# Attention of a decoder layer on one core: a new order of VectorE's and GpSimd's work, and a new layout of PSUM

### What does this kernel compute?

```python
q = rmsnorm(rope(h @ w_qc @ w_qup)); k = rmsnorm(rope(h @ w_k)); v = h @ w_v
kc, vc = mean of k, v over blocks of 32 tokens               # 2 blocks
sc_raw = q @ kc * scale
pc = softmax([sc_raw masked, sink])                          # compressed branch
comp_out = pc @ vc
ps = softmax(causal scores)                                  # selected branch
sel_out = ps @ v
pw = softmax([causal scores, sink])                          # window branch
sw_out = pw @ v
g = sigmoid(q @ w_gate + b_gate); g = g / max(sum(g), 1e-6)
out = g0 * comp_out + g1 * sel_out + g2 * sw_out
x1 = layernorm(x + (out @ w_out_group @ w_out))
```

### What was edited?

In each tile's work on VectorE:
- The scores' unscaled arguments and the sink stand in one tensor of three columns a head, `u3`; its maximum is one reduction in place of two maxima of pairs, and one subtraction takes the place of two.
- The factor 1/8 goes into the keys' factor `gg`, so that the scaled copy `sc8` and its product on GpSimd fall away.
- The exponentials leave their sums in the denominators' tensor directly (the copy L535 falls away). Denominators are multiplied by the gates' denominators and by the gates' sum, and one reciprocal of 24 columns gives all three weights; another of 24 gives the gates.
- The variance of the layer norm (tile s-8) is written as a tenth column beside the mean squares of tile s-1, and one power on GpSimd serves both; only in the last slots, without new tiles, a power of its own is left.
- The order of the steps is new (see the diff).

On GpSimd mixing is the first step of a slot, the two rotation products are one instruction over the two halves in turned order, then gates, then the power. In PSUM the scores use a ring of three banks, 4 to 6, by halves of tiles: each half waits only for the exponentials of the half three before it, and ScalarE signals after each half. In every third tile the two halves lie in banks 6 and 4, and VectorE reads them in two pieces. Mixed values share bank 2 with the turned queries, mixed weights turned are in bank 7. TensorE projects the output before it turns queries and keys, and the mixed values wait for the copy of the turned queries as well.

```diff
@@ TensorE @@
                 if e.live:
                     e.wait(pe, qT_copied)
                     e.wait(pe, k_means)
-                    e.free(pe, exped, 1)
+                    S, _ = ps_S(e.t)
                     for j in range(2):
-                        nc.tensor.matmul(ps_S[:, j, :], idb[:, :], maskb[:, :], start=True, stop=False,
+                        if 2 * e.t + j >= 3:
+                            pe.wait_ge(exped, 2 * e.t + j - 2)
+                        nc.tensor.matmul(S[:, j, :], idb[:, :], maskb[:, :], start=True, stop=False,
                                          skip_group_check=True)
...
+                if k.live:
+                    k.wait(pe, mT_copied)
+                    k.free(pe, y_added, 1)
+                    before = Tile(at, 1)
+                    if before.live:
+                        before.wait(pe, squared)
                     for c in range(4):
...
+                        last = nc.tensor.matmul(ps_y, mT[:, c, :], wc[:, c, :], start=(c == 0), stop=(c == 3))
+                    last.then_inc(y_done, 1)
                 if d.live:
                     d.wait(pe, roped)
                     d.wait(pe, k_normed)
...
-                if k.live:
-                    k.wait(pe, mT_copied)
...
                     h.free(pe, mT_copied, 1)
+                    if d.live:
+                        d.wait(pe, qT_copied)
@@ ScalarE @@
                     e.free(act, mixed, 4)
-                    for g in range(H):
...
+                    e.free(act, mixing, 2)
+                    _, Sh = ps_S(e.t)
+                    for j in range(2):
+                        for g in range(4 * j, 4 * j + 4):
+                            last = nc.scalar.activation(E[:, e.u4, g, :], Sh[:, j, g % 4, 0:D], ACT.Exp,
+                                                        bias=nb[:, e.u2, g:g + 1], scale=rinv[:, e.u4, g:g + 1],
+                                                        accum_out=den[:, e.u2, g, 1:2])
+                        last.then_inc(exped, 1)
@@ GpSimd, behind the mixing @@
+                if b.live:
+                    b.wait(pool, kq_copied)
+                    b.free(pool, roped, 1)
+                    q = qk[:, b.u4, :, :]
+                    G.tensor_tensor(tb[:, :, :].rearrange("p h (w k) -> p h w k", w=2),
+                                    q[:, :, 0:32].rearrange("p h (w k) -> p h w k", w=2)[:, :, ::-1, :],
+                                    sin[:, :].rearrange("p (w k) -> p w k", w=2).unsqueeze(1).to_broadcast([P, 9, 2, 16]),
+                                    ALU.mult).then_inc(sined, 1)
...
                 if k.live:
                     k.wait(pool, ln_var)
-                    G.tensor_tensor(rs[:, k.u2, :], ve[:, k.u2, :], halfneg[:, 0:1], ALU.pow).then_inc(ln_rstd, 1)
+                if k.live and not b.live:
+                    G.tensor_tensor(rs[:, k.u2:k.u2 + 1], ve[:, :], halfneg[:, 0:1], ALU.pow).then_inc(ln_rstd, 1)
                 if b.live:
                     b.wait(pool, mean_sq)
...
+                    w = 10 if k.live else 9
+                    G.tensor_tensor(rinv[:, b.u4, 0:w], ms[:, b.u2, 0:w], halfneg[:, 0:w],
+                                    ALU.pow).then_inc(inv_rms, 1)
@@ VectorE @@
+                if e.live:
+                    e.wait(dve, scored)
+                    _, Sh = ps_S(e.t)
+                    parts = (slice(0, 1), slice(1, 2)) if e.t % 3 == 1 else (slice(0, 2),)
...
+                    for part in parts:
+                        n_max = n.add(V.tensor_reduce(mx2[:, part, :, 0], Sh[:, part, :, 0:D], AX.X, ALU.max))
...
+                if k.live:
+                    k.wait(dve, y_done)
+                    k.wait_ring(dve, x_in, 16)
+                    k.free(dve, x1_done, 2)
+                    V.tensor_tensor(r[:, k.u2, :], ps_y, xt[:, k.u2, :], ALU.add).then_inc(y_added, 1)
+                if b.live:
+                    b.wait(dve, squared)
+                    n_ss = n.add(V.tensor_reduce(ss[:, :], sq[:, b.u2, :, :], AX.X, ALU.add))
...
+                if d.live:
+                    d.wait(dve, kT_copied)
+                    V.tensor_reduce(KB[:, d.u2, :, :, 64:66],
...
+                    n_mc = n.add(V.tensor_reduce(mc[:, :], u3[:, :, :], AX.X, ALU.max))
...
+                    n_arg = n.add(V.tensor_tensor(arg[:, e.u2, :, 0:3], u3[:, :, :],
+                                                  mc[:, :].unsqueeze(2).to_broadcast([P, H, 3]), ALU.subtract))
+                if b.live:
+                    n.upto(n_ta)
+                    b.wait(dve, sined)
+                    V.tensor_tensor(q[:, :, 0:32], ta[:, :, :], tb[:, :, :], ALU.add).then_inc(roped, 1)
+                if e.live:
+                    n.upto(n_arg)
+                    dve.sem_inc(args, 1)
                 if f.live:
                     f.wait(dve, small_exp)
...
+                    n_dg = n.add(V.tensor_scalar(dg[:, :, :], ex[:, f.u2, :, 4:7], 1.0, None, ALU.add))
+                    n.add(V.tensor_reduce(den[:, f.u2, :, 0], ex[:, f.u2, :, 0:3], AX.X, ALU.add))
+                    n_den = n.add(V.tensor_tensor(den[:, f.u2, :, 2], den[:, f.u2, :, 1], ex[:, f.u2, :, 3], ALU.add))
+                    n.upto(n_dg)
+                    n_rdg = n.add(V.reciprocal(rdg[:, :, :], dg[:, :, :]))
...
+                    n.add(V.tensor_tensor(dd[:, :, :], den[:, f.u2, :, :], dg[:, :, :], ALU.mult))
+                    n.upto(n_rdg)
+                    n.add(V.tensor_reduce(gs[:, :], rdg[:, :, :], AX.X, ALU.add))
+                    n.settle()
+                    n.add(V.scalar_tensor_tensor(dd[:, :, :], gs[:, :].unsqueeze(2).to_broadcast([P, H, 3]), 1e-6,
+                                                 dd[:, :, :], ALU.max, ALU.mult))
+                    n.settle()
+                    n.add(V.reciprocal(wt[:, :, :], dd[:, :, :]))
+                    n.settle()
                     f.free(dve, mixed, 2)
...
+                    n.add(V.tensor_tensor(pa[:, f.u2, :], wt[:, :, 1], wt[:, :, 2], ALU.add))
                     V.scalar_tensor_tensor(pc[:, f.u2, :, :], ex[:, f.u2, :, 0:2], 1.0 / 32,
```

More of the change, by code:

```diff
@@ L294, in slot @@
                                         idf[:, :]).then_inc(turned, 1)
-                if k.live:
-                    k.wait(pe, mT_copied)
-                    k.free(pe, y_added, 1)
-                    before = Tile(at, 1)
-                    if before.live:
-                        before.wait(pe, squared)
-                    for c in range(4):
-                        last = nc.tensor.matmul(ps_y, mT[:, c, :], wc[:, c, :], start=(c == 0), stop=(c == 3))
-                    last.then_inc(y_done, 1)
                 if a.live:
@@ L376, in _ @@
             n.add(G.memset(halfneg[:, :], -0.5))
-            n.add(G.memset(root[:, :], D ** -0.5))
             G.memset(later.blank, 0.0).then_inc(later.pattern_made, 1)
@@ L457, in slot @@
                 b, c, d, e, f, k, l = (Tile(at, m) for m in (1, 2, 3, 4, 5, 8, 9))
+                if e.live:
+                    e.wait(dve, scored)
+                    _, Sh = ps_S(e.t)
+                    parts = (slice(0, 1), slice(1, 2)) if e.t % 3 == 1 else (slice(0, 2),)
+                    mx2, s52 = (v.rearrange("p (a h) w -> p a h w", a=2) for v in (mx[:, :].unsqueeze(2), s5[:, e.u2, :, :]))
+                    for part in parts:
+                        n_max = n.add(V.tensor_reduce(mx2[:, part, :, 0], Sh[:, part, :, 0:D], AX.X, ALU.max))
+                    e.free(dve, gate_args, 2)
+                    for part in parts:
+                        last = V.tensor_copy(s52[:, part, :, :], Sh[:, part, :, D:W])
+                    last.then_inc(scores_kept, 1)
+                    n.upto(n_max)
+                    e.wait(dve, inv_rms)
+                    e.free(dve, exped, 2, 2)
+                    V.scalar_tensor_tensor(nb[:, e.u2, :], mx[:, :], -1.0, rinv[:, e.u4, 0:H], ALU.mult,
+                                           ALU.mult).then_inc(maxed, 1)
@@ new lines, in slot @@
+                if k.live:
[6 more added lines that the diff above has]
+                    n_ss = n.add(V.tensor_reduce(ss[:, :], sq[:, b.u2, :, :], AX.X, ALU.add))
+                if k.live:
+                    k.wait(dve, y_added)
+                    n_bn = n.add(V.bn_stats(st[:, :], r[:, k.u2, :]))
@@ new lines, in slot @@
+                if b.live:
+                    n.upto(n_ss)
+                    b.free(dve, inv_rms, 2)
+                    V.tensor_scalar(ms[:, b.u2, 0:9], ss[:, :], 1.0 / D, 1e-6, ALU.mult, ALU.add).then_inc(mean_sq, 1)
+                if k.live:
+                    n.upto(n_bn)
+                    n_mv = n.add(V.bn_aggr(mv[:, k.u2, :], st[:, :]))
+                if d.live:
+                    d.wait(dve, kT_copied)
+                    V.tensor_reduce(KB[:, d.u2, :, :, 64:66],
+                                    KB[:, d.u2, :, :, 0:D].rearrange("p b h (n k) -> p (b h) n k", n=2),
```

(12 more changed lines are left out.)

185 lines of the change are left out of this document (50 added, 135 removed).

### Where does the old version spend its time?

One profiled execution on the slowest core, in us unless ns is written; L12 is line 12 of the kernel. 1 busy time (PEld: TensorE's weight loads), 2 busy tenths in 40 slices (PEclk: granted clock), 3 DMA queues, 4 the chain that ended last, 5 costly groups with the idle time before them and its releaser, 6 DMA issues.

```text
span 766.1 us, 17009 instructions
## 1 busy us (share of the span) xinstructions
PE 566.3 (74%) x4773; PEld 430.0 (56%) x4773; DVE 554.0 (72%) x1891; ACT 444.2 (58%) x1363; POOL 460.7 (60%) x553
## 2 busy tenths in 40 slices
PE   4766777777777775797998897873109898989864
PEld 2444555555555554465676665552008888888831
DVE  2589999999999985368688988963406666666514
ACT  2588777878787772496687565430005555555515
POOL 4568777777777753555556487778741444445533
PEclk9999889999998897598999999885559999999998
DMA  6144444531111111200111111011111222122164
GB/s 233 55 161 174 172 149 145 179 122 34 34 44 33 37 31 31 73 26 22 36 40 40 36 54 33 29 50 46 53 45 50 66 58 71 53 70 61 37 204 130
DMA packets 69468, 57.78 MB, mean 75 GB/s; under 512 B 22133, under 2 KB 64250, under 8 KB 67074
## 3 DMA queue, kind: packets, MB, share of 16 engines
q1 hardware_dynamic: 64450, 46.14, 19.5%
q0 software_dynamic: 4352, 8.47, 3.3%
q10 hardware_dynamic: 576, 2.10, 0.7%
HBM read 25.86 MB, written 31.33 MB: 75 GB/s over the span
## 4 chain that ended last, share of the span: by engine, by line
PE 19%; issue 17%; POOL 15%; DMA 3%; DVE 3%; ACT 2%; SPq 1%; POOLq 0%; ACTq 0%; DVEq 0%
PE ps L1300 8%; POOL l_keys L957 6%; POOL disp_dram L982 5%; PE ps L1325 4%; PE ps L1306 2%; PE ps L1336 2%; POOL l_rs L964 2%; POOL x_xr L969 2%; DMA l_R<-y_dram 1%; PE ps L1280 1%; DMA out_x<-l_keys 1%; ACT l_keys L1398 1%; POOL y_dram L1409 1%; POOL l_W1l L973 1%; PE ps L827 1%
## 5 line engine op out<-in xcount | busy, mean ns | idle before, releaser
L1409 POOL DMA_INDIRECT y_dram<-l_keys,m_blk x72 | 70.5, 979 | 97.2 <-ACT l_keys L1376 83.2
L350 ACT ACTIVATE a_E<-a_ps,a_nb,a_sc 128x64 f32<-128x64 f32 x256 | 99.6, 408 | 10.6 <-DVE a_nb L473 9.6
L431 POOL TENSOR_TENSOR a_rinv<-a_ms,a_halfneg 128x9 f32<-128x9 f32 x32 | 57.7, 1803 | 33.4 <-DVE a_ms L546 33.4
L309 PE MATMUL a_ps<-a_tab,a_xTt 128*128 128x512 f32 x64 | 38.9, 692 | 46.9 <-DVE a_r L488 41.5
L982 POOL DMA_INDIRECT disp_dram<-l_R,x_pos x64 | 62.9, 983 | 17.5 <-issue 17.3
L957 POOL TENSOR_TENSOR l_keys<-x_kT,l_table 128x1024 f32<-128x1024 f32 x32 | 62.0, 1937 | 6.7 <-ACT x_kT L906 6.4
L1441 DVE TENSOR_SCALAR m_lin<-ps 128x512 f32<-128x512 f32 x36 | 24.9, 691 | 49.5 <-PE ps L1306 48.4
L964 POOL TENSOR_TENSOR l_rs<-x_ve,l_halfneg 128x2 f32<-128x2 f32 x32 | 23.9, 748 | 57.2 <-DVE x_ve L1113 56.9
L350 ACT ACTIVATION_READ_ACCUMULATOR a_E<-a_ps,a_nb,a_sc 128x1 f32 x256 | 53.3, 208 | 0.0
L1376 ACT ACTIVATE l_keys<-ps,m_blk 128x128 f32<-128x128 f32 x72 | 22.6, 364 | 44.1 <-PE ps L1325 43.5
L1022 DVE TENSOR_SCALAR l_R<-x_r,x_mv,l_rs 128x256 f32<-128x256 f32 x32 | 20.3, 635 | 35.1 <-POOL l_rs L964 27.7
(11 more groups left out here) (234 smaller groups left out, 1943.8 us busy)
## 6 DMA issues: line engine op xcount, KB each, us to landing
disp_dram<-l_R SPq DMA_DIRECT2D x16, 1040.0 KB, 4.2
m_blk<-disp_dram SPq DMA_DIRECT2D x72, 65.0 KB
a_xTt<-in_xT SPq DMA_DIRECT2D x32, 64.0 KB, 3.8
l_W1l<-in_w SPq DMA_DIRECT2D x1, 2048.0 KB
a_VB<-v_dram SPq DMA_DIRECT2D x128, 16.0 KB, 2.0
a_xt<-in_x SPq DMA_DIRECT2D x32, 64.0 KB, 2.0
x_dram<-a_xo SPq DMA_DIRECT2D x32, 64.0 KB, 1.7
x_xa<-x_dram SPq DMA_DIRECT2D x32, 64.0 KB, 1.9
```

Of the source, the lines that this page charges most:

```text
L309: nc.tensor.matmul(flat[:, 0:512], xTt[:, a.u2, :], wqkv[:, 0:512], start=True, stop=True)
L350: last = nc.scalar.activation(E[:, e.u4, g, :], ps_Sh[:, g // 4, g % 4, 0:D], ACT.Exp, bias=nb[:, e.u2, g:g + 1], scale=sc8[:, e.u4, g:g + 1],
L431: G.tensor_tensor(rinv[:, b.u4, :], ms[:, b.u2, :], halfneg[:, 0:9], ALU.pow).then_inc(inv_rms, 1)
L1409: G_.indirect_dma_start(out=Y[:, :], out_offset=bass.IndirectOffsetOnAxis(ap=blk[:, (2 * q + j) % NB, P:P + 1].bitcast(I32), axis=0), in_= ...
```

### How long did it take before?

| | |
|---|---|
| median of 3 runs | 760.65 us |
| the profiled execution, its own time | 767.93 us |
| span of the profiled execution | 766.1 us |
| busy: TensorE / VectorE / ScalarE / GpSimd | 566.3 / 554.0 / 444.2 / 460.7 us |
| mean granted clock of TensorE | 0.891 |
| attention block | from the start to about 302 us |

### Did it help?

Faster: a run takes 2.5% less time than it did.

The kernel after takes 740.93 us (median of 4 runs, 737.67 to 743.96), the kernel before 760.20 us beside it (4 runs, 759.28 to 760.77): a ratio of 0.9747, 95% interval 0.9698 to 0.9795. The forecast was 742.8 us in 733 to 756. The profiled execution took 743.96 us with a span of 741.5 us.

What follows compares the result with a forecast made beforehand. VectorE, held up by GpSimd, was taken as the bound, then a ScalarE-TensorE circle of 8.1 us a slot. Savings of 11.4, 5 and 1.5 us make 17.9: 767.93 to 750.0 profiled, 742.8 us as median, range 733 to 756.

Steps and rivals of the forecast that it cites:

- The bound: VectorE bounds the kernel before, 98% busy, GpSimd holding it 2.3 us a slot; after the change it needs 5.8 to 6.2.
- GpSimd's two unknowns: GpSimd's slot after the change: merged rotation instruction taken as 0.8 us, ten-column power as 1.8 plus about 0.2 us.
- The circle: Loop from ScalarE's query copy to mixed-values copy, TensorE's output projection, turning, next query copy: 7.93 us a slot, the new bound.
- The clock: TensorE's 1.8 us in the circle, divided by granted clock 0.90, become 2.0, making the slot 8.1 us.
- The steady stage: Slots 9 to 32: 23 slots of 8.1 us and a last of 6.9, against 204.6 before: -11.4 us.
- The ramp, slots 4 to 8: Scores no longer wait for all exponentials of the tile before: 5 us less taken, ends 0 and 6.8.
- The end: Slots 33 on, the last tile's chain through every engine: 1.5 us less, ends 0 and 4.
- The sum: Whole kernel: 17.9 us less, profiled 767.93 to 750.0; less the 7.3 us above the median, 742.8 us.
- Rival 1: Circle at 7.93 us without clock loss, and the whole of both ramps: 26 us less, 734; chance 0.13.
- Rival 2: TensorE's clock worsens to 0.75 through idling each slot, slot 8.5 us: 755, midway 750; chance 0.12.
- Rival 3: GpSimd's products hold VectorE between residual add and arguments, slack 0.9 us: slower, up to 777; chance 0.08.
- Rival 4: VectorE is not unloaded, slots 8.5 us again and ramps as now: 759 to 762; chance 0.05.

Runs made afterwards that it cites:

- the kernel with halves: The changed kernel with before's two score banks, PSUM layout and TensorE order, each half of the scores waiting for half the previous tile's exponentials: 706.32 us; repeated, 705.47 us.

### Why was the prediction right, and where not?

**The bound.** Right. VectorE was the bound, held by GpSimd's products. Its work is now 6.0 us a slot (144.65 / 24), between the 5.8 and 6.2 forecast; the only instruction held is the negated maximum, as was said. GpSimd's two unknowns came as taken: rotation product 0.81 for 0.8, power 2.00 for 1.8 + 0.2; its slot is 5.3 us (126.35 / 24) for 5.7.

**The circle.** Right, and shown from three sides: doubling its TensorE part lengthens every slot, three times the work beside it lengthens none, and taking 1.16 us of ScalarE's copies out of it shortens the slot by 1.03. Its terms were 5.46 + 0.67 + 0.99 + 0.81 = 7.93; they measured 5.43 + 0.71 + 0.99 + 0.75 = 7.88.

**The clock.** The price was right, 8.1 us forecast and 8.08 measured as the mean of slots 9 to 31 by the query copies, but not the way of reckoning it, so the agreement is in part luck (8.13 in the second trace of after). The loss is not spread over all slots as 1.8 us divided by 0.90: most slots run at full clock, 7.88, and eight of the 24 take 8.0 to 8.9. The text also said that the clock "follows what TensorE does, and its share of work in a slot hardly changes". The mean indeed hardly moved (0.90 to 0.92), but the projection twice and the mixed weights turned thrice moved it to 0.84 and 1.00.

**The steady stage.** -9.7 us for -11.4. The forecast took 23 slots of 8.1 and a last of 6.9, 193.2; it took 194.9. The last slot is 6.7 by its query copies, as said; the rest, 1.7 us, is the mark itself. Seen by the query copy, which lies in the circle, the 24 slots took 192.55, where before took 205.64: -13.1 (-10.6 in the second trace of after). VectorE's maximum stood early at slot 9, in a ramp not yet in step.

**The ramp, slots 4 to 8.** The term that failed: -5 was taken, -2.8 measured. By the query copies these five slots even took 38.37 us for 36.96 before, 1.4 more (35.52, 1.4 less, in the second trace of after), so the ramp gave little or nothing, and the steady slots made it up. "Slots 4 to 6 then need ScalarE's 5.5" held for two of them (5.43 and 5.53); the next three took 9.46, 9.32 and 8.63 where 5.5, 6.4 and 7.9 stood. What was not priced is that earlier slots ask earlier for a load that stands behind a fill of 1 MB (2.59 us of waiting in slot 6; with the load first that slot took 5.9). The low clock was priced at 1.8 us for all five slots, and that was too little: it was 0.91 before and 0.80 now in this stretch, and in slot 7 it nearly doubles the output projection:

```profile
53.69 2.08 PE L299 MATMUL a_ps<-a_wc,a_mT 128*128 128x128 f32 x8 [2.20 <-ACT a_mT L380]
```

**The end.** -1.8 for -1.5.

**The sum.** -15.0 in the attention block for -17.9. The step "with the same difference the forecast is 742.8" was sound: it removed the 7.3 us that the profiled execution stood above the median, and the trace now shows such an excess in the later stages (461 us there against 448.5 to 454.1 in the others). But 15.0 us less than 760.65 would be 745.7, and that the median was met within 2 us is in part luck: 4 us between 15.0 and the 19.3 of the medians no trace assigns to a cause, and the later comparison of the same kernels has 13.6.

**The rivals.** Rival 1 (no loss to the clock, whole ramps) fell: clock 0.92, ramp -2.8. Rival 2 (clock of 0.75) fell, but its mechanism is real: with the projection twice the idle time of 2.04 us was followed by the low level in every slot from 8 on, and the clock from 65 to 265 us was 0.84. Rival 3 (products on the way to the arguments) did not occur; they lie in VectorE's wait for the projection. The kernel with mixing last shows its price once VectorE is near its bound: 8 us, not slower than before. Rival 4 fell with VectorE's 74%.

**What the prediction did not ask** is whether the two halves of the change belong together. The new order on VectorE and GpSimd was worth 40 to 52 us with the PSUM of before; ring, shared bank and the order they force give back 21 of the 40, and 35 of the 52 that signals by halves give. They put a loop of two engines where there had been slack, and it binds only because VectorE no longer does.

### What carries over to other kernels?

When the full engine is relieved, look for the next circle and not only for the next full engine: add up the steps from one engine's instruction through the others back to the same instruction a slot later. A shared bank that forces an order between steps of different tiles is such a step, and it is free only as long as something slower covers it; after each relief, try the bank layouts and orders again, one at a time. An order on one engine may be worth little until the engine that feeds it has its own: mixing first gave 1.3 us in the kernel before and 8 in the kernel with halves.

### What was not expected of the hardware?

- TensorE's clock went with what it did in its wait for the copy: idle for 2.04 us before the projection, the stage's clock was 0.93; idle for 1.17 us, with idle time filled by work nobody needs, 1.00 in all 200 us. With 2.04 us of idle and twice the projection behind, it was 0.84, although TensorE had more work in each slot. The same 2.04 us stand before the fast and the slow projections of after, so what picks its slow slots stays open. Eight records take 0.99 us from start to the next group at the upper level (2.4 GHz) and 16 take 3.36 where nearly all is at the lower (1.2 GHz, granted 0.54).
- GpSimd also holds VectorE instructions with one tensor input: 0.67 us instead of 0.15 for nine columns, 0.81 instead of 0.34 for 128, each until GpSimd's product ended. The Trainium skill, SBUF — State Buffer, in its section "Who interferes with whom", gives this for instructions in a two-port mode as for those with two inputs. These rows agree, and show it for nine columns, though no row says in which mode an instruction ran.
- The power on GpSimd (2.00 us) holds nothing: the cosine product and the arguments, both inside it, took 0.45 and 0.18 us. By the same section a GpSimd instruction that reads SBUF would hold them for its whole length; these rows do not agree, and the measurement decides.
- A power of ten columns took 2.00 us where nine took 1.80 and one 0.61 (with GpSimd's new order in the kernel before). From nine columns to ten it grows by 0.20 us, where the product grows by 0.23 us from 288 columns (0.81) to 512 (1.04).
